# Expert stage: three one-hot buffers in place of four, and sums made in place

## What was changed

`left` and `right` have three buffers in place of four; unit 3 uses the buffer of unit 0 again, and waits for that unit's four pieces (`c_done`). In the later blocks the four steps of unit 3 stand behind pieces 4, 8, 9 and 10; before, they stood behind pieces 0, 2, 4 and 6. In block 0 one unit in place of two is built ahead; units 1 and 2 are built whole behind pieces 1 and 5, where before the steps of units 2 and 3 stood behind pieces 1 to 4 and 5 to 8. The sum with the loaded rows is written in their own place (`yb`), without `res`; so rows are loaded only once the store before has landed.

```diff
-            left = [sb(f"left{n}", [P, UQ, P], BF16)[:] for n in range(2)] + [unit[:, n].bitcast(BF16) for n in range(2)]
+            left = [sb("left0", [P, UQ, P], BF16)[:]] + [unit[:, n].bitcast(BF16) for n in range(2)]
...
-            right = [sb(f"right{n}", [P, UQ, 2, 2, LO], F16)[:] for n in range(2)] + [
+            right = [sb("right0", [P, UQ, 2, 2, LO], F16)[:]] + [
                 unit[:, 2 + n].rearrange("p q (s e c) -> p q s e c", s=2, e=2) for n in range(2)]
...
-            res = sb("res", [P, W, D], F32)
...
-                    if not first:
-                        store(i - 1, 0)
-                    load_y(i, 0)
-                    if not first:
-                        store(i - 1, 1)
-                    load_y(i, 1)
+                    for w in range(W):
+                        if not first:
+                            store(i - 1, w)
+                            sp.wait_ge(st_out[w], 16 * i)
+                        load_y(i, w)
...
-                        if first:
-                            if u >= 2:
+                        if u == 3:
+                            dve.wait_ge(c_done, NP * i + 4)
+                        elif first:
+                            if u >= 1:
                                 dve.wait_ge(up_lo, ND2)
+                        elif u == 0:
+                            dve.wait_ge(c_done, NP * i)
                         else:
                             dve.wait_ge(c_done, NP * i - NP + 4 * u + 4)
...
                 def finish(i, w, first):
                     dve.wait_ge(d_yb[w], 16 * i + 16)
-                    if not first:
-                        dve.wait_ge(st_out[w], 16 * i)
-                    else:
+                    if first:
                         dve.wait_ge(x_undo, 2)
...
-                    early_units = 2 if first else 3
-                    for u in range(early_units):
+                    for u in range(1 if first else 3):
                         for step in build(i, u, first):
                             step()
                     steps = {}
-                    for u in range(early_units, NUN):
-                        for m, step in enumerate(build(i, u, first)):
-                            steps[2 * m if not first else 4 * u - 7 + m] = step
+                    if first:
+                        steps = {1: build(i, 1, True), 5: build(i, 2, True)}
+                    left_rows, onehot_rows, right_0, right_1 = build(i, 3, first)
+                    steps.update({4: [left_rows], 8: [onehot_rows], 9: [right_0], 10: [right_1]})
                     for n in range(NP):
                         if n == 8:
                             low(i, 7, first)
                         times_c(i, n)
-                        if n in steps:
-                            steps[n]()
+                        for step in steps.get(n, []):
+                            step()
```

More of the change, by code:

```diff
@@ L1326, in store @@
                     sp.wait_ge(add_done[w], i + 1)
-                    sp.dma_start(out_blk[i, :, w], res[:, w]).then_inc(st_out[w], 16)
+                    sp.dma_start(out_blk[i, :, w], yb[:, w]).then_inc(st_out[w], 16)
                 body(0, True)
@@ L1472, in left_rows @@
                             dve.wait_ge(p_w, i + 1)
-                        if first:
-                            if u >= 2:
+                        if u == 3:
+                            dve.wait_ge(c_done, NP * i + 4)
+                        elif first:
+                            if u >= 1:
                                 dve.wait_ge(up_lo, ND2)
+                        elif u == 0:
+                            dve.wait_ge(c_done, NP * i)
                         else:
                             dve.wait_ge(c_done, NP * i - NP + 4 * u + 4)
-                        dve.tensor_tensor(out=left[u].rearrange("p q (c d) -> p q c d", d=2),
+                        dve.tensor_tensor(out=left[u % 3].rearrange("p q (c d) -> p q c d", d=2),
                                           in0=ids[:, 0, w, q0:q0 + UQ].unsqueeze(2).broadcast_to([P, UQ, P // 2, 2]),
@@ L1495, in right_rows @@
                         ins = dve.tensor_tensor(
-                            out=right[u][:, hs].rearrange("p q s e (c d) -> p q (s e) c d", d=2),
+                            out=right[u % 3][:, hs].rearrange("p q s e (c d) -> p q (s e) c d", d=2),
                             in0=onehot[:, hs].rearrange("p q (c d) -> p q c d", d=2).unsqueeze(2).broadcast_to(
@@ L1524, in finish @@
                     dve.wait_ge(d_yb[w], 16 * i + 16)
-                    if not first:
-                        dve.wait_ge(st_out[w], 16 * i)
-                    else:
+                    if first:
                         dve.wait_ge(x_undo, 2)
                     dve.wait_ge(up_done[w], i + 1)
-                    dve.scalar_tensor_tensor(out=res[:, w], in0=ups[w][:, 0:D], scalar=unscale[:, bass.ds(W * i + w, 1)],
+                    dve.scalar_tensor_tensor(out=yb[:, w], in0=ups[w][:, 0:D], scalar=unscale[:, bass.ds(W * i + w, 1)],
                                              in1=yb[:, w], op0=ALU.mult, op1=ALU.add).then_inc(add_done[w], 1)
@@ L1592, in c_piece @@
                         for s in range(2):
-                            last = pe.matmul(cps[n % 3][:, :, q], left[u][:, pc * PC + q], right[u][:, pc * PC + q, s],
+                            last = pe.matmul(cps[n % 3][:, :, q], left[u % 3][:, pc * PC + q], right[u % 3][:, pc * PC + q, s],
                                              start=(s == 0), stop=(s == 1))
```

## The program it belongs to

```python
def reference(x, ...):                       # x: 2 x 2048 x 256, float32
    xn = _layernorm(x)
    return x + attention(xn, ...) + experts(xn, ...)

def experts(x, w_q, keys, expert_down, expert_up, norm_w):
    xn = _rmsnorm(x, norm_w)
    ...                                      # 8 heads choose 8 of 4096 experts each
    fs, pk = jax.lax.top_k(all_sc, K)
    fi = jnp.take_along_axis(all_idx, pk, axis=-1)
    wd, wu = expert_down[fi], expert_up[fi]
    hidden = jax.nn.gelu(jnp.einsum('btd,bthkd->bthk', xn, wd), approximate=False)
    hidden = hidden * jax.nn.relu(fs)
    return jnp.einsum('bthk,bthkd->btd', hidden, wu)
```

## Where the time went without the edit

| what | value |
|---|---|
| device time, median of 3 runs (lowest to highest) | 1778.33 us (1777.8 to 1780.54) |
| profiled execution: its own time, span | 1779.38 us, 1777.7 us |
| mean granted TensorE clock, share of full | 0.981 |
| TensorE matmul (PE) busy | 1673.9 us, 94% |
| VectorE (DVE) busy | 1474.2 us, 83% |
| ScalarE (ACT) busy | 851.8 us, 48% |
| GpSimd (POOL) busy | 123.5 us, 7% |
| wide compare of one unit (L1478), in the expert stage | 2.28 us each |

### Profiler output for the unedited kernel

How to read it: one execution, slowest core, us unless ns; L and a number is a source line. 1 busy time by engine, 2 the same in 40 slices (tenths; PEclk the granted TensorE clock), 3 DMA queues, 4 the chain that set the end, 5 groups by cost and what they waited for, 6 DMA issues and landing times. The chain is left out here.

```text
span 1777.7 us, 45921 instructions
## 1 busy us (share of the span) xinstructions
PE 1673.9 (94%) x16962; PEld 1411.5 (79%) x16962; DVE 1474.2 (83%) x4646; ACT 851.8 (48%) x2126; POOL 123.5 (7%) x240
## 2 busy tenths in 40 slices
PE   6999999999999999999954899999999999999999
PEld 5677787777777777778644788888988888889888
DVE  5588888888888888888885888888889888888896
ACT  2755556555555665555534333444444334444442
POOL 1000000000000000000038000000000000000000
PEclk9999999999999999999967899999999999999999
DMA  6011110001110011111400000000000000000000
GB/s 194 7 38 40 38 40 31 19 32 40 40 38 31 19 34 38 40 38 40 194 27 11 8 24 24 16 22 6 22 22 22 22 22 16 22 6 22 22 22 12
DMA packets 47253, 60.41 MB, mean 34 GB/s; under 512 B 5744, under 2 KB 38512, under 8 KB 46704
## 3 DMA queue, kind: packets, MB, share of 16 engines
q1 hardware_dynamic: 47216, 59.92, 10.3%
HBM read 43.98 MB, written 15.93 MB: 34 GB/s over the span
## 5 line engine op out<-in xcount | busy, mean ns | idle before, releaser
L1388 ACT ACTIVATE tok_h<-early 128x512 f16<-128x512 f32 x256 | 161.3, 630 | 307.4 <-DVE early L1512 306.9
L301 PE MATMUL ups<-upw_h,tok_l 128*128 128x256 f16 x1024 | 280.5, 274 | 21.0 <-DVE tok_l L1520 21.0
L302 PE MATMUL ups<-upw_l,tok_h 128*128 128x256 f16 x1024 | 280.3, 274 | 0.0
L303 PE MATMUL ups<-upw_h,tok_h 128*128 128x256 f16 x1024 | 280.2, 274 | 0.0
L303 PE MATMUL dps<-zb,wd_h 128*128 128x256 f16 x1024 | 279.1, 273 | 0.0
L302 PE MATMUL dps<-zb,wd_h 128*128 128x256 f16 x1024 | 279.1, 273 | 0.0
L301 PE MATMUL dps<-zb,wd_l 128*128 128x256 f16 x1024 | 279.1, 273 | 0.0
L1377 ACT ACTIVATE early<-dps,undo_d 128x512 f32<-128x512 f32 x256 | 175.8, 687 | 179.9 <-PE dps L303 178.5
L1512 DVE SCALAR_TENSOR_TENSOR early<-cps,g_s,early 128x512 f32<-128x512 f32 x256 | 189.9, 747 | 80.3 <-ACT early L1377 49.0
L523 ACT ACTIVATE prob<-sim,negmax 128x144 f32<-128x144 f32 x512 | 188.1, 392 | 26.0 <-DVE negmax L838 26.0
L1520 DVE TENSOR_TENSOR tok_l<-early,tok_h 128x512 f16<-128x512 f32 x256 | 175.1, 684 | 3.6
(11 more groups left out here) (216 smaller groups left out, 3745.9 us busy)
## 6 DMA issues: line engine op xcount, KB each, us to landing
xin<-in_L_attn_x SPq DMA_DIRECT2D x17, 256.0 KB, 3.6
z_scratch<-zhl SPq DMA_DIRECT2D x16, 256.0 KB, 2.0
share<-in_L_ffn_expert_down SPq DMA_DIRECT2D x16, 256.0 KB, 2.8
share<-in_L_ffn_expert_up SPq DMA_DIRECT2D x16, 256.0 KB, 3.0
xres<-in_L_attn_x SPq DMA_DIRECT2D x16, 256.0 KB, 2.7
out<-y SPq DMA_DIRECT2D x32, 128.0 KB, 1.7
early<-in_L_ffn_expert_down SPq DMA_DIRECT2D x1, 4096.0 KB, 12.7
rows<-in_L_ffn_expert_up SPq DMA_DIRECT2D x1, 4096.0 KB, 22.1
```

The lines of the kernel that those rows point to most:

```text
L301: pe.matmul(outp, wl, xh, start=first, stop=False)
L302: pe.matmul(outp, wh, xl, start=False, stop=False)
L303: return pe.matmul(outp, wh, xh, start=False, stop=last)
L1388: act.activation(tok_piece(tok_h, n), tok_piece(g, n), ACT.Copy).then_inc(tok_hi, 1)
```

## Timing with the edit

| | before | after |
|---|---|---|
| device time, median (lowest to highest) | 1778.13 us (1777.80 to 1780.54, 4 runs) | 1766.33 us (1766.17 to 1766.50, 4 runs) |
| profiled execution: its own time, span | 1779.38 us, 1777.7 us | 1766.50 us, 1764.8 us |
| mean granted TensorE clock | 0.981 | 0.981 |
| PE, DVE, ACT busy | 1673.9, 1474.2, 851.8 us | 1673.5, 1470.3, 852.5 us |
| one block of the expert stage | 50.75 us | 49.88 us |

The engines do the same work in less time. The length of a block is worked out from VectorE's first multiply in block 1 and in block 7: (1329.41 - 1024.90) / 6 before, (1324.52 - 1025.23) / 6 after.

The account below looks back on a forecast made before the run. The prediction took TensorE to bound the expert stage, with one 1.19 us wait in each of 15 later blocks. Its sum, 1778.3 - 15 + 2 = 1765 us, was stated as 1766 us, range 1761 to 1774.

Parts of the forecast that it names:

- The main cause: Later blocks: TensorE's 1.19 us wait at the first up projection of w 0 goes, as unit 3's work moves behind piece 8.
- The count along both engines: From the down projection's end: last low at about 14.3 us against TensorE's 15.2; unit 3 at 20.2 against 20.0.
- The gain of a block: Each of 15 later blocks: TensorE waits 0.2 us in place of 1.19, net 1.0 us, so 15 us.
- what the new deadline costs: Piece 12 in each later block: TensorE due at 20.0 us, VectorE done at 20.2, a wait of 0.2 us.
- Block 0: Paid once: unit 1 (5.1 us) built behind piece 1, 2.9 us leave before the first up projection; about 2 us slower.
- The forecast's own sum: Whole kernel: 1778.3 - 15 + 2 = 1765 us, with 1766 us named as the forecast.
- The transfers cost nothing: Longer store and load chain has time: sum near 18 us of the block, next rows read at its end, near 29.
- The way to slower: Unit 3 comes 1.5 us later than counted, TensorE waits 1.4 us at piece 12 each block: 1783 us; slower 0.07.

## Afterwards

### Why the prediction was right in its time, and where its terms were off

**The main cause held.** Between two down projections TensorE makes the weights of a block in 16 pieces, and VectorE builds the one-hot matrices for them in units of four pieces (unit 3 is for pieces 12 to 15). There TensorE sets VectorE two deadlines: the remainder of piece 7, before the up projection of w 0, and unit 3 of the one-hot matrices, before piece 12. Before the change unit 3 was built ahead of the first deadline, and TensorE waited there 17.8 us in 15 blocks, 1.19 us each. The change moves about 3 us of VectorE's work from the first stretch to the second. The first wait vanished, one of 0.31 us came at piece 12, and a block fell from 50.75 to 49.88 us: 15 x 0.87 = 13.1 us. With this order in the later blocks alone, and four buffers, separate sums and the old block 0 kept, the kernel took 1765.63 us against 1778.68 us, the whole gain. The forecast was 1766 us, the time 1766.33 us.

**The count along both engines was good to 0.1 us.** It put the last remainder at 14.3 us after the down projection (the trace: 14.4) and unit 3 at 20.2 us (20.3). What made it reliable was to count start to start and not by durations, as neighbours on VectorE overlap by 0.08 us, and to let VectorE wait for a piece where it would be ahead: of the 2.9 us moved away, only 0.8 us (14.4 against 15.2) is left as a lead at the first deadline once the old lateness is made up, for VectorE now waits for pieces 3 and 4 (0.28 and 0.43 us).

**The gain of a block was a little over-counted.** The forecast was 1.0 us (1.19 less a wait of 0.2), so 15 us; it was 0.87 us, so 13.1 us. The term that was off is what the new deadline costs: 0.2 us forecast, 0.31 us as the matmul's wait. Counted by what comes back it is 0.39 us in the traces (0.27 us by the medians, 1761.38 against 1765.47 us): with the 0.40 us sum moved behind that deadline, and the next block's rows loaded early in both kernels, a block took 49.50 in place of 49.89 us. The piece that waited also ran 0.64 us in place of 0.47, since its weight loads were held up as well; a wait of matmuls alone understates the cost. That holds for the old wait too, and the forecast counted it short: against the 49.50 us of the kernel in which neither wait is left, a block before lost 50.75 - 49.50 = 1.25 us where the wait reads 1.19. So the gain is 1.25 - 0.39 = 0.86 us.

**Block 0 was mis-stated, and this hid the miss above.** In block 0 VectorE cannot build the units that lie on the up weights' rows until GpSimd is done with the up weights; the change builds unit 1 behind that wait too. The forecast was +2 us; the trace has +0.4 us (104.8 to 105.3 us from the start of GpSimd's scaling of the up weights to the first multiply of block 1). Two steps failed.
- The work added behind the wait for GpSimd was put at 5.1 - 2.9 = 2.2 us. But the last product of unit 3 stood behind piece 8 before as well, so that only 1.7 us left the stretch before the first up projection. That makes 3.4 us, and the traces have 3.8 (17.9 us from the end of the wait to that up projection before, 21.7 after). About 0.5 us of it came back behind it, a term that the forecast lacks: TensorE's granted clock was at its lower level (0.50) from the wait until 992 to 993 us in both kernels, and the later the up projection began, the less of it ran there. From the end of the wait to the first multiply of block 1 it is 1024.90 - 969.03 = 55.9 us before and 1025.23 - 966.15 = 59.1 us after, +3.2 us.
- The forecast put nothing for taking VectorE's build of unit 1 away from the stretch ahead of the wait, where VectorE would be idle. But that build held GpSimd up. Without it GpSimd's scaling took 28.35 in place of 31.15 us and the wait ended 2.8 us sooner. Putting a build that nobody reads back into that stretch brought 31.23 us and a time of 1768.96 us, 2.6 us more than 1766.33. With block 0 alone in the new order the kernel took 1779.52 us against 1778.68 us, ratio 1.0006 (0.9997 to 1.0016), and the scaling took 28.35 us.

So the sum 15 - 2 = 13 stood for 13.1 - 0.4 = 12.7 by the traces, where the spans have 12.9 and the medians 11.8. The two terms missed by 1.9 and 1.6 us in opposite ways. The forecast's own sum, 1778.3 - 15 + 2, is 1765.3 us; the 1766 that it names is 0.7 us above it, for no stated reason. That the time came out right to 0.3 us is luck on both counts; the mechanism, and 13.1 of the 15 us, are not.

**The transfers cost nothing, as forecast, but the reason given looked at the wrong transfer.** The forecast asked when the sum's own rows are read again, near 29 us. What comes first in that queue is the load for the next down projection. With the sum of w 1, whose store stands ahead of it, made two pieces later, that load was issued 2.9 us before its use in place of 6.3, TensorE waited 0.51 us for it in each block, and the kernel took 1769.38 us in place of 1766.33. With the load put ahead of the store, and the sum still late, it took 1761.38 us.

**The way to slower did not come.** It supposed unit 3 1.5 us late at piece 12 in each block. It was 0.3 us late.

### What to carry to other kernels

List an engine's work against each deadline that another engine sets for it, and move work from the stretch that is late to the one that has slack; the gain is the old wait less the new, however much work was moved. Before calling work on a waiting engine free, ask whom that engine waits for and whether the work slows that one down. An operation that starts a store also sets when everything behind it in the same queue starts: before moving it, measure issue to use for each load behind it.

### What the runs showed of the hardware

VectorE's builds slow GpSimd down, though the two use no common buffer. These are the 16 scalings of the rows in the kernel before (min/median/max ns of one):

```profile
L1352 POOL TENSOR_SCALAR rows<-rows,up_s x16: 1557/1570/3902, 920.1 to 949.7; 128x512 f32<-128x512 f32 x16
```

and VectorE beside them, where two units are built:

```profile
935.32 2.29 DVE L1478 TENSOR_TENSOR left<-ids,iota 128x4096 bf16<-128x4096 bf16 x1
937.53 0.69 DVE L1486 TENSOR_TENSOR onehot<-ids,iota 128x1024 f16<-128x1024 bf16 x1
938.25 2.65 DVE L1495 TENSOR_TENSOR right<-onehot,wpart 128x2048 f16<-128x2048 f16 x2
940.82 2.69 DVE L1478 TENSOR_TENSOR left<-ids,iota 128x4096 bf16<-128x4096 bf16 x1
```

The four scalings beside these builds, one by one:

```profile
935.66 3.90 POOL L1352 TENSOR_SCALAR rows<-rows,up_s 128x512 f32<-128x512 f32 x1
939.54 2.70 POOL L1352 TENSOR_SCALAR rows<-rows,up_s 128x512 f32<-128x512 f32 x1
942.23 3.24 POOL L1352 TENSOR_SCALAR rows<-rows,up_s 128x512 f32<-128x512 f32 x1
945.45 2.70 POOL L1352 TENSOR_SCALAR rows<-rows,up_s 128x512 f32<-128x512 f32 x1
```

One scaling takes 1.57 us. Beside the first unit two of them lose 2.33 and 1.13 us, beside the second 1.67 and 1.13 us; so the second unit, 5.1 us of work, cost GpSimd 2.8 us, which is the difference between 31.15 and 28.35 us. VectorE pays as well: 2.69 us for the wide compare at 940.82 and 2.65 us for a pair of products, where the same take 2.28 and 2.36 us in the later blocks.

The Trainium skill, "SBUF — State Buffer", section "SBUF: two separate sides", says that VectorE and GpSimd share one pair of ports, and that whichever operation of the two starts first holds it for its whole length while the other is blocked; among VectorE's operations it names those with two inputs from this memory, where that of GpSimd reads it too. This case's trace agrees in part. The two engines do hold each other up, and the scaling of 3.90 us began 0.34 us into a wide compare of 2.29 us, which has two such inputs, and lost 2.33 us, the 1.95 us that the compare had left and 0.38 us more. But the second wide compare, at 940.82, began while a scaling ran on to 942.24, and took 0.41 us longer than in the later blocks and not 1.42 us. The build of 5.1 us cost 2.8 us and not 5.1. So blocking for whole operations is not what the rows of a sequence show, as far as GpSimd's spans in a profile can be trusted, and no run here shows by what rule the two take turns.
